# Cross attention: scores of the next batch ahead of this batch's weight transposes

## What was changed

On TensorE, both halves of the next batch's scores move ahead of the transposes of the same half of this batch; the two halves of batch 0 are issued ahead of the loop. Weighing of the batch before moves behind the first transposes, its projection behind the second ones. In the last step the transposes of the normalised rows stand ahead of the projection. VectorE's calls are put in an order to match. ScalarE and GpSimd keep their programs.

```diff
--- before.py
+++ after.py
@@ -1206,23 +1206,20 @@
                 dve.tensor_reduce(neg_max[:, u % 2, :], s_ps[u % 2], AX.X, ALU.max, negate=True).then_inc(neg_ready, 1)
 
             def step(b):
-                maximum(2 * b)
-                if b == 0:
-                    select(2, range(KD))
-                if b >= 1:
-                    invert_sums(b - 1)
-                    if b == B - 2:
-                        deviation(deviations[0], 0)
-                    copy_weights(2 * b - 1, 1)
                 if b >= 2:
                     add_output(b - 2)
-                maximum(2 * b + 1)
-                if b == 0:
-                    select(3, range(KD))
+                if b == B - 2:
+                    deviation(deviations[0], 0)
+                if b < B - 1:
+                    maximum(2 * b + 2)
+                    invert_sums(b)
+                copy_weights(2 * b, 0)
                 if b >= 1:
                     spread_sums(b - 1)
                     normalise(b - 1)
-                copy_weights(2 * b, 0)
+                if b < B - 1:
+                    maximum(2 * b + 3)
+                    copy_weights(2 * b + 1, 1)
 
             def copy_weights(u, ch):
 
@@ -1272,6 +1269,10 @@
                 dve.tensor_scalar(c.xn[:, b, :], c.x_sb[:, b, :], c.meanvar[:, b, 0:1], c.rstd[:, b:b + 1],
                                   ALU.subtract, ALU.mult).then_inc(xn3_ready, 1)
 
+            maximum(0)
+            select(2, range(KD))
+            maximum(1)
+            select(3, range(KD))
             batches(dve, step)
             add_output(B - 2)
             deviation(deviations[1], 1)
@@ -1381,24 +1382,26 @@
             pe.wait_ge(consts, c.n_x_consts)
             scores(0, 0)
             project_queries(2)
+            scores(0, 1)
+            project_queries(3)
+            pe.wait_ge(q_rest_ready, 3)
 
             def step(b):
-                scores(b, 1)
-                if b == 0:
-                    project_queries(3)
-                    pe.wait_ge(q_rest_ready, 3)
+                if b < B - 1:
+                    scores(b + 1, 0)
+                transpose_weights(b, 0, b == 0)
                 if b >= 1:
                     weigh(b - 1)
                     transpose_inverse(b - 1)
-                transpose_weights(b, 0, b == 0)
                 if b < B - 1:
-                    scores(b + 1, 0)
-                if b >= 1:
-                    project(b - 1)
-                if b == B - 1:
+                    scores(b + 1, 1)
+                else:
                     transpose_xn(0)
                     transpose_xn(1)
+                    project(b - 1)
                 transpose_weights(b, 1, False)
+                if 1 <= b < B - 1:
+                    project(b - 1)
 
             def transpose_xn(i):
```

## The program it belongs to

```python
qh, kh, vh = heads(layernorm(x) @ Wq.T), heads(k), heads(v)      # k, v = split(ctx @ Wkv.T)
scores = jnp.einsum('bhqd,bhkd->bhqk', qh, kh) * inv_sqrt_d
scores = jnp.where(causal, scores, finfo.min)
attn = softmax(scores, axis=-1)
out = jnp.einsum('bhqk,bhkd->bhqd', attn, vh)
x = x + merge_heads(out) @ Wout.T
# then: layernorm(x), gate logits, top 2 experts
```

## Baseline

| what | us |
|---|---|
| time, median of 3 runs (518.08 to 527.51) | 520.34 |
| the profiled execution: time, span | 518.53, 516.8 |
| busy of the span: TensorE, VectorE, ScalarE, GpSimd | 486.8, 345.4, 317.1, 161.3 |
| cross attention, stretch 300.3 to 372.0: TensorE, VectorE, ScalarE, GpSimd busy | 65.0, 50.1, 59.0, 65.9 |
| one batch in its loop (first exponential to first exponential, 325.92 to 333.59) | 7.67 |
| `transpose_weights(b, 0)` of b = 2 and b = 7 start at | 322.00, 360.35 |
| GpSimd: end of the splits, rows 0 to 3 normalised, rows 4 to 6 normalised | 360.5, 366.5, 371.1 |

### Its profile

The page is one execution under the profiler, slowest core; times in us unless marked ns, Lnnn a source line. Parts: engine busy times, 40 slices in busy tenths (PEclk is TensorE's granted clock), DMA queues, the critical chain, the costliest instruction groups (busy, mean ns, idle before and its releaser), DMA issues. The chain is left out here.

```text
span 516.8 us, 11948 instructions
## 1 busy us (share of the span) xinstructions
PE 486.8 (94%) x4187; PEld 414.7 (80%) x4196; DVE 345.4 (67%) x735; ACT 317.1 (61%) x770; POOL 161.3 (31%) x189
## 2 busy tenths in 40 slices
PE   7999999999999999999999899999639999999997
PEld 3888888888898888888769877777537888888885
DVE  5777766667744766666658566777474666766766
ACT  3867777778525777777675179899313454454453
POOL 5640000012100000000000187999713476676320
PEclk9999999999999999999999999999858999999999
DMA  9711112211100122120000043442043665656547
GB/s 263 236 27 59 61 61 61 61 61 43 38 24 5 60 62 61 61 61 20 1 1 2 15 149 124 128 157 87 0 164 122 185 182 137 179 162 148 178 115 243
DMA packets 25077, 49.12 MB, mean 95 GB/s; under 512 B 3009, under 2 KB 12242, under 8 KB 25042
## 3 DMA queue, kind: packets, MB, share of 16 engines
q1 hardware_dynamic: 21986, 42.10, 27.1%
q0 software_dynamic: 2304, 6.04, 3.8%
q10 hardware_dynamic: 752, 0.52, 0.4%
HBM read 42.48 MB, written 6.17 MB: 94 GB/s over the span
## 5 line engine op out<-in xcount | busy, mean ns | idle before, releaser
L1073 POOL MEMSET x_v_pad<- 128x1024 f32 x1 | 1.0, 952 | 164.7 <-POOLq L304 164.7
L766 PE MATMUL psum<-a_xt_hi,a_qk_hi 128*128 128x512 f32 x124 | 52.1, 421 | 0.0
L677 DVE COPY a_weights_t<-psum 64x384 f32<-64x384 f32 x32 | 17.9, 560 | 51.0 <-PE psum L905 50.9
L1148 ACT ACTIVATE x_probs<-psum,x_neg_max 128x128 f32<-128x128 f32 x128 | 45.9, 407 | 6.2 <-DVE x_neg_max L1206 6.2
L766 PE MATMUL psum<-a_xt_hi,a_qk_lo 128*128 128x512 f32 x124 | 48.7, 393 | 0.0
L766 PE MATMUL psum<-a_xt_lo,a_qk_hi 128*128 128x512 f32 x124 | 48.3, 390 | 0.0
L1731 ACT ACTIVATE e_inner_hi<-psum 128x512 fp32r<-128x512 f32 x23 | 13.8, 598 | 54.1 <-PE psum L1928 54.1
L1917 PE MATMUL psum<-expert_w_hi,e_x_hi 128*128 x92 | 38.5, 418 | 1.2 <-ACT e_x_hi L1711 1.2
L920 PE MATMUL psum<-a_weights_t,a_v 64*128 64x64 f32 x256 | 35.8, 270 | 4.0 <-issue 2.8
L1847 DVE TENSOR_TENSOR e_inner_lo<-psum,e_inner_hi 128x512 fp32r<-128x512 f32 x23 | 15.9, 691 | 34.8 <-ACT e_inner_hi L1731 34.8
L547 ACT ACTIVATE a_probs<-a_shifted 128x256 f32<-128x256 f32 x32 | 13.4, 418 | 41.6 <-DVE a_shifted L643 41.6
(11 more groups left out here) (268 smaller groups left out, 1513.1 us busy)
## 6 DMA issues: line engine op xcount, KB each, us to landing
x_k_t<-in_expert_wo SPq DMA_DIRECT2D x23, 512.0 KB, 3.8
a_qk_raw<-in_wqk SPq DMA_DIRECT2D x32, 256.0 KB, 2.7
x_xn_t<-in_expert_w SPq DMA_DIRECT2D x14, 512.0 KB, 3.8
a_wv_raw<-in_wv SPq DMA_DIRECT2D x17, 256.0 KB, 2.8
xn_dram<-xn SPq DMA_DIRECT2D x2, 1024.0 KB
x_sb<-in_x SPq DMA_DIRECT2D x2, 512.0 KB, 5.0
x_k_t<-in_wo SPq DMA_DIRECT2D x1, 1024.0 KB, 10.6
x_v<-in_wo SPq DMA_DIRECT2D x1, 1024.0 KB, 12.5
```

The costliest lines, as they stand in the source:

```text
L677: dve.tensor_copy(weights_t[SEG:P, :, :], t_ps[SEG:P, :, :]).then_inc(wt_ready, 1)
L766: last = pe.matmul(out, pick_l(left[a], k), pick_r(right[b], k), start=start and n == 0, stop=n == 3 * KD - 1, skip_group_check=not start)
L1148: last = act.activation(probs[:, ch, place, :], s_ps[ch][:, place, :], ACT.Exp, bias=neg_max[:, ch, place:place + 1], accum_out=sums[:, b ...
```

## Forecast, written ahead of the run

The loop was taken as bound by ScalarE and TensorE together. Six batches +17.6 us, the first about +1.9, about 1.5 back at the end: +18 us, forecast 538 us, range 531 to 544.

## Measured

Slower: a run takes 7.2% more time than it did.

The changed kernel took 556.88 us (median of 4, 552.69 to 558.86) against 519.66 us: ratio 1.0724, 95% interval 1.0688 to 1.0761. The ratios here compare fast executions alone, so they are not quite the quotients of the medians. The profiled executions have spans of 516.8 us before and 557.1 us after. The loss is nearly all in the cross attention: its projection of the last batch starts at 371.90 before and at 410.16 after, 38.3 us later, and what follows takes 144.9 and 146.9 us.

What follows compares the result with a forecast made beforehand.

Steps and rivals of the forecast that it cites:

- The change aims at ScalarE's 0.69 us wait a batch for the row maxima: Inside the loop: removing ScalarE's wait for row maxima whole would be worth about 0.7 us a batch, 5 us in all.
- transposes behind scores stall the copy 1.4 us in one half, and the weighing behind them makes it 2.4 us in the other: ScalarE's copy of transposed weights: transposes done 2.8 us after the half, ScalarE there at 1.4; weighing adds 1.08 us.
- A batch lasts 10.6 us: Loop: halves of 4.96 and 5.65 us, a batch +2.9 us over 7.67; six such batches give +17.6 us.
- The first batch costs 1.9 us more, the end gives 1.5 back: Loop ends: first batch, without weighing, about +1.9 us; at the end about 1.5 us comes back net.
- TensorE's pieces keep the durations of the rows of before: Unstated, in the loop: scores 1.62 us, transposes 1.04 and weighing 1.08, taken from the profile before.
- time to be had back: At the end: TensorE's 3.6 us wait for GpSimd's rows vanishes; with the delayed projection about 1.5 us comes back net.

## Review

### Why the prediction was wrong

The forecast was 538 us (531 to 544), slower by 18 us; 556.88 us were measured, slower by 37.2. The direction, and the wait that causes it, were right; one term, the fall of TensorE's clock, was missing, and that of the batch was too small.

The main cause of the measured outcome: putting the next batch's scores in front of this batch's transposes makes ScalarE, which copies the transposed weights in the middle of its next half, wait for them. Its copies waited 44.5 us in the changed kernel against 1.1 before. TensorE, which waits for ScalarE in turn, stands idle twice a batch, and its granted clock, 1.00 in every batch but the last before, fell to 0.63 to 0.86 in five of the six batches from 318 to 397. With the order inside the loop put back, and the rest of the change kept, the kernel took 520.4 us (1.0041 times the kernel before, where the change took 1.0724 times). About 23 us of the loss are the order at the full clock, about 14.5 us the clock.

- *The change aims at ScalarE's 0.69 us wait a batch for the row maxima.* Right: that wait fell from 6.2 us in all to 1.2.
- *Scores and transposes are released by the same event, so transposes behind scores stall the copy 1.4 us in one half, and the weighing behind them makes it 2.4 us in the other.* Right in kind and size: 1.42 and 2.52 us in the one batch that stood at the full clock. With the weighing moved to the front and TensorE's idle time filled, a batch fell from 11.02 to 9.91 us: the weighing, priced at 1.08 us, cost 1.11.
- *A batch lasts 10.6 us.* Too small: at the full clock it lasted 11.02. The halves were 5.11 and 5.91 us, not 4.96 and 5.65: from the half's end to the scores 0.18 us passed and not 0.1, and from the start of the weighing to the copy 1.21 and not 1.08. Such hand-overs from engine to engine stand on the chain at each link, 0.4 us a batch: six batches cost 20.1 us, not 17.6.
- *The first batch costs 1.9 us more, the end gives 1.5 back.* With the idle time filled the last batch's first transposes came 22.4 us later than before, 2.3 more than the six batches' 20.1, and the last projection 21.3, so 1.1 came back up to there. But the time behind that projection, which the sum had at nothing, went from 144.9 to 147.0 us, so that the end cost 1.0 us in all; why it is longer was not looked into, and it is 146.9 in the changed kernel too.
- *TensorE's pieces keep the durations of the rows of before.* This is the step that failed, and it was not said: the sum took 1.62 us for scores, 1.04 for transposes and 1.08 for weighing from a loop in which TensorE idled 0.22 us at a time. The changed loop leaves it idle twice a batch, for 0.7 to 2.4 us, and the granted clock fell to 0.63 to 0.86 in five of six batches; at the lower level eight transposes took 1.76 to 1.90 us from their start to the next row's, and not 0.93 to 1.03. These pieces now stand on the chain that ScalarE waits for: in the batch from 355.40 its two stalls were 4.09 and 3.12 us in place of 2.52 and 1.42, 3.27 us more, and by just that the batch was longer (14.29 us in place of 11.02). With products that nobody reads put into those idle stretches, and the order kept, the loop ran at 1.00 and the kernel took 542.4 us (1.0446 times the kernel before in place of 1.0724): 14.5 us were the clock. Without the clock's fall the forecast would still have been 4 us short, but the time inside its range.

The two levels can be seen on the changed kernel's TensorE timeline, a half that begins at the full clock (2.4 GHz) and ends at the lower one (1.2 GHz), with the idle stretch of 1.81 us ahead of it (the granted clock is 1.00 from 362.88 to 363.41 and 0.50 from 365.33 to 367.09):

```profile
362.88 0.60 PE L1334 MATMUL psum<-x_mask,ident_b 128*128 128x512 bf16 x2 [1.81 <-ACT x_probs L1148]
...
365.33 1.97 PE L1364 MATMUL psum<-ident,x_probs 128*128 128x128 f32 x8
367.09 1.91 PE L1377 MATMUL psum<-x_wout,x_heads_t 128*128 128x256 f32 x4
369.69 1.03 PE L1334 MATMUL psum<-x_mask,ident_b 128*128 128x512 bf16 x2 [0.68 <-ACT x_probs L1148]
```

From 362.88 to the transposes 2.45 us pass, where 1.63 did at the full clock, and the transposes take 1.76 us to the next row's start.

The trace of the kernel before held this price already. In its last batch TensorE waited 1.86 and 1.75 us for GpSimd's rows, a wait that the forecast counted only as time to be had back; the granted clock was 0.50 from 366.57 to 367.48, and the eight transposes behind it took 1.71 us to the next row's start:

```profile
366.57 1.12 PE L1412 MATMUL psum<-ident,xn 128*128 128x128 f32 x4 [1.75 <-POOL xn L1101]
367.48 1.91 PE L1363 MATMUL psum<-ident,x_probs 128*128 128x128 f32 x8
```

The Trainium skill, on the page "TensorE: Matmul & The Clock Gate", section "HAM oscillation — how this bites in real kernels", describes a loop in which waits for transfers between short bursts of matmuls put the engine back to its lower clock again and again. This trace agrees, with waits for ScalarE of 0.7 to 2.4 us: the clock fell in five of the six batches from 318 to 397, and held where the same loop's idle stretches were cut to 0.9 us or less.

### What to carry to other kernels

When two pieces of work are released by the same event, the one whose consumer arrives first has to go first; look for that consumer in the program that was not edited. Where a change turns a dense engine into one that waits, durations read from the dense loop can be too short, as here (0.93 and 1.76 us for the same eight transposes): price TensorE's pieces at both levels of its clock, and look for rows at the lower level behind idle stretches of the kernel before. A wait that two paths share is paid once, so a stall may not be added to a wait that already delays the same engine: with scores in front of transposes in one half of each batch alone, the batch grew by 0.41 us and not by 1.4, as ScalarE waited 0.80 us for row maxima at the same time.

### What was not expected of the hardware

Giving TensorE useless work in its idle stretches made a kernel faster: 816 matmul records in its cross attention in place of 746, and 542.4 us in place of 556.9. And a loop whose order fixed the work exactly did not repeat exactly: batches of the same instructions took 11.02 to 14.71 us in one execution, as the clock fell at different places in them. With the idle time filled six of them agreed within 0.01 us.
